# Attention with one-bank units for maxima and projections, two score pairs, and rows stacked from SBUF

## The edit

A unit is now one bank of `pair_a`, and both pairs `pair_b` hold scores in turn. A slot's maxima are two units, each with a reduce of its own. The four products of a slot run as maximum half 0, scores half 1, scores half 0, maximum half 1, and the masks follow in the same order. The projection of a chunk has four units for q and k, two for v and two for the output, at slots of their own. Query and key columns are ordered so that the rows go to `stack` straight from SBUF, with no DRAM tensor in between.

```diff
-PROJECT_SLOTS = (8, 16)
-V_SLOT = 24
-OUT_SLOT = 7
+PROJECT_SLOTS = (8, 10, 16, 18)
+V_SLOTS = (24, 26)
+OUT_SLOTS = (7, 9)
...
-        slots = [sh.pair_a, sh.pair_b[0]]
-        ps_scores = sh.pair_b[1]
+        banks = [sh.pair_a[:, 0], sh.pair_a[:, 1]]
+        ps_scores = sh.pair_b
...
-        def stack_halves(eng, which, b, mt):
-
-            eng.wait_ge(qk_lo_made, 2 * (KT * b + mt) + which + 1)
-            n = KT * b + mt
-            for s, src in enumerate((qk_hi, qk_lo)):
-                eng.dma_start(halves[which, mt, s], src[:, which, mt].bitcast(F32)).then_inc(written[which], 16)
-            eng.wait_ge(written[which], 32 * (n + 1))
...
+        def stack_rows(eng, which, b, mt):
+
+            parts = ((1, 2), (0, 1))[which], ((0,), (2,))[which]
+            made = 2 * (KT * b + mt) + which + 1
+            for src, done, to in ((qk_hi, qk_hi_made, parts[0]), (qk_lo, qk_lo_made, parts[1])):
+                eng.wait_ge(done, made)
+                for half in range(2):
+                    for part in to:
+                        at = 64 * half + HD * part
+                        eng.dma_start(stack[which][at:at + HD, b % 2, G * mt:G * (mt + 1)].bitcast(F32),
+                                      src[64 * half:64 * (half + 1), which, mt].bitcast(F32)
+                                      ).then_inc(stacked[which][mt], 16)
...
                     if unit >= 2:
                         pe.wait_ge(a_taken, unit - 1)
-                    return slots[unit % 2]
+                    return banks[unit % 2]
...
+                def project(unit, b, n):
+
+                    mt, which = n // 2, n % 2
                     ln.made(pe, b)
                     out = use(unit)
                     c = slice(mt * P, (mt + 1) * P)
-                    for which in range(2):
+                    for kt in range(KT):
+                        ins = split3(pe, out, wqk_hi[:, which, kt, c], wqk_lo[:, which, kt, c], x_hi[b % 2][:, kt],
+                                     x_lo[b % 2][:, kt], start=(kt == 0), stop=(kt == KT - 1))
+                    ins.then_inc(a_full, 1)
...
+                def max_scores(unit, m, n, half):
 
                     b, g, q, pair = m // G, m % G, n // 2, n % 2
...
                     out = use(unit)
                     end = k_end(q)
...
+                    rows = slice(64 * half, 64 * half + K_MAX)
+                    return pe.matmul(out[:, 0:end], stack[0][rows, b % 2, 2 * g + pair, q * P:(q + 1) * P],
+                                     stack[1][rows, b % 2, 2 * g + pair, 0:end], start=True, stop=not causal)
...
+                def scores_free(m, u):
+
                     if u == 0:
                         pe.wait_ge(max_stacked, 64 * (m + 1))
-                    if B_UNITS * m + u > 0:
-                        pe.wait_ge(b_taken, B_UNITS * m + u)
+                    if B_UNITS * m + u >= 2:
+                        pe.wait_ge(b_taken, B_UNITS * m + u - 1)
...
+                        scores_free(m, u)
                         if t < last_slot(b):
-                            assert unit == max_unit(b, t)
-                            max_scores(unit, G * b + (t + LAG) // 8 + 1, (t + LAG) % 8)
-                        scores(m, t % 8)
...
+                            m2, n = G * b + (t + LAG) // 8 + 1, (t + LAG) % 8
+                            max_rows(m2, n)
+                            first = max_scores(unit, m2, n, 0)
+                            scores(m, u, 1)
+                            both = scores(m, u, 0)
+                            second = max_scores(unit + 1, m2, n, 1)
+                            if causal:
+                                first = max_masked(unit, n)
+                                scores_masked(u, 1)
+                                both = scores_masked(u, 0)
+                                second = max_masked(unit + 1, n)
+                            first.then_inc(a_full, 1)
+                            both.then_inc(b_full, 1)
+                            second.then_inc(a_full, 1)
...
                 def take_max(unit, m, n):
                     q, pair = n // 2, n % 2
-                    dve.wait_ge(a_full, unit + 1)
-                    out = neg_max[:, m % 2, q].rearrange("p (h a) -> p a h", a=2)[:, pair]
-                    dve.tensor_reduce(out, slots[unit % 2][:, :, 0:k_end(q)], AX.X, ALU.max,
-                                      negate=True).then_inc(a_taken, 1)
+                    for half in range(2):
+                        j = 2 * half + pair
+                        dve.wait_ge(a_full, unit + half + 1)
+                        dve.tensor_reduce(neg_max[:, m % 2, q, j:j + 1], banks[(unit + half) % 2][:, 0:k_end(q)], AX.X,
+                                          ALU.max, negate=True).then_inc(a_taken, 1)
...
 def head_columns(w):
 
-    return w.reshape(-1, H, HD)[:, head_order()].reshape(-1, D)
+
+    return w.reshape(-1, H, HD)[:, head_order()].reshape(-1, KT, 2, HG, HD).transpose(0, 1, 2, 4, 3).reshape(-1, D)
```

More of the change, by code:

```diff
@@ L1045, in attention_phase @@
         before = LORA_UNITS if lora else 0
-        base = before + 3 + 8 + LAG
+        base = before + 2 * KT + 2 + 2 * (8 + LAG)
         def last_slot(b):
             return SLOTS - 8 - LAG if b == B - 1 else SLOTS
[L1052 to L1057, removed]
-            return n
-        def unit_at(b, t):
-            return base + sum(units_before(c, SLOTS) for c in range(b)) + units_before(b, t)
@@ L1063, in max_unit, with others_at @@
[L1063 to L1071, removed]
+        def others_at(b, t):
+            if b > 0 and t in OUT_SLOTS:
+                return 1
+            return int(b < B - 1 and (t in PROJECT_SLOTS or t in V_SLOTS))
@@ L1073, in norms_before, with unit_at, out_unit, v_unit @@
+        def unit_at(b, t):
+            n = base
+            for c in range(b + 1):
+                for at in range(SLOTS if c < b else t):
+                    n += others_at(c, at) + (2 if at < last_slot(c) else 0)
+            return n
+        def out_unit(b, half):
+            return unit_at(b + 1, OUT_SLOTS[half]) if b < B - 1 else unit_at(B - 1, SLOTS) + half
+        def v_unit(b):
+            return unit_at(b - 1, V_SLOTS[1]) if b > 0 else before + 2 * KT + 1
         def norms_before(b, t):
@@ L1184, in project, with project_v @@
                     c = slice(mt * P, (mt + 1) * P)
-                    for which in range(2):
+                    for kt in range(KT):
+                        ins = split3(pe, out, wqk_hi[:, which, kt, c], wqk_lo[:, which, kt, c], x_hi[b % 2][:, kt],
+                                     x_lo[b % 2][:, kt], start=(kt == 0), stop=(kt == KT - 1))
+                    ins.then_inc(a_full, 1)
+                def project_v(unit, b, half):
+                    out = use(unit)
+                    for q in range(2):
+                        t = slice((2 * half + q) * P, (2 * half + q + 1) * P)
@@ L1189, in project @@
                     ins.then_inc(a_full, 1)
[L1191 to L1200, removed]
@@ L1202, in max_scores, with max_rows @@
-                def max_scores(unit, m, n):
+                def max_rows(m, n):
+                    if n == 0 and m % G % 2 == 0:
+                        for which in range(2):
+                            pe.wait_ge(stacked[which][m % G // 2], 96 * (m // G + 1))
+                def max_scores(unit, m, n, half):
                     b, g, q, pair = m // G, m % G, n // 2, n % 2
-                    if n == 0 and g % 2 == 0:
-                        for which in range(2):
-                            pe.wait_ge(stacked[which][g // 2], 96 * (b + 1))
@@ L1208, in max_scores @@
                     out = use(unit)
                     end = k_end(q)
[L1210 to L1216, removed]
@@ L1217, in max_scores, with max_masked @@
-                    ins.then_inc(a_full, 1)
-                def scores(m, u):
-                    b, g, k, pair = m // G, m % G, u // 2, u % 2
+                    rows = slice(64 * half, 64 * half + K_MAX)
+                    return pe.matmul(out[:, 0:end], stack[0][rows, b % 2, 2 * g + pair, q * P:(q + 1) * P],
+                                     stack[1][rows, b % 2, 2 * g + pair, 0:end], start=True, stop=not causal)
+                def max_masked(unit, n):
+                    q = n // 2
+                    return pe.matmul(banks[unit % 2][:, q * P:k_end(q)], mask[:, 0], mask[:, 1], start=False, stop=True)
@@ L1222, in scores @@
+                def scores_free(m, u):
                     if u == 0:
                         pe.wait_ge(max_stacked, 64 * (m + 1))
-                    if B_UNITS * m + u > 0:
-                        pe.wait_ge(b_taken, B_UNITS * m + u)
+                    if B_UNITS * m + u >= 2:
+                        pe.wait_ge(b_taken, B_UNITS * m + u - 1)
+                def scores(m, u, half):
+                    b, g, k, pair = m // G, m % G, u // 2, u % 2
                     lo = q_start(k)
```

(138 more changed lines are left out.)

53 lines of the change are left out of this document (17 added, 36 removed).

## What the kernel has to compute

```python
def _L0_attn_ref(x, Wq, bq, Wk, bk, Wv, bv, Wo, bo):
    ...
    q, k, v = (proj(Wq, bq), proj(Wk, bk), proj(Wv, bv))
    scores = jnp.einsum('bhqd,bhkd->bhqk', q, k) / jnp.sqrt(jnp.float32(HD))
    ...
    scores = scores + bias                       # ALiBi
    scores = jnp.where(causal, scores, jnp.finfo(scores.dtype).min)
    attn = jax.nn.softmax(scores, axis=-1)
    ctx = jnp.einsum('bhqk,bhkd->bhqd', attn, v)
    ...
    return ctx @ Wo + bo

def _L1_attn_ref(x, Wq, bq, Bq, Aq, ...):        # no mask, no bias; q, k, v and o have low-rank updates
    ...
```

## The kernel as it stood

| | |
|---|---|
| runs | 1903.51, 1903.79, 1907.38 us; median 1903.79 us |
| profiled execution | 1910.8 us; its span 1909.0 us |
| mean granted TensorE clock | 0.843 of full |
| busy: TensorE, VectorE, ScalarE, GpSimd | 80%, 52%, 39%, 27% of the span |
| masked attention (layer 0) | about 281 to 610 us of the span |
| unmasked attention (layer 1) | about 1237 to 1611 us of the span |

### Profiler output for the unedited kernel

The page is one execution under the profiler, slowest core; times in us unless marked ns, Lnnn a source line. Parts: engine busy times, 40 slices in busy tenths (PEclk is TensorE's granted clock), DMA queues, the critical chain, the costliest instruction groups (busy, mean ns, idle before and its releaser), DMA issues. The chain is left out here.

```text
span 1909.0 us, 27540 instructions
## 1 busy us (share of the span) xinstructions
PE 1522.3 (80%) x8876; PEld 1117.5 (59%) x8876; DVE 988.5 (52%) x2066; ACT 747.4 (39%) x1167; POOL 507.8 (27%) x492
## 2 busy tenths in 40 slices
PE   4589944899999876899478999457788887978996
PEld 4579933445454355899467898333344332767995
DVE  4655544444443256645466645446756661655553
ACT  2334421343433433344343444214645554533441
POOL 2531333111121025213454212321221210551133
PEclk9689976687897776899687999867989997878998
DMA  5234427223250022344232243262250500422443
GB/s 171 91 97 155 136 86 133 57 56 80 34 112 2 1 91 94 101 150 138 87 122 74 86 153 125 57 135 57 57 110 3 111 2 9 134 76 70 157 138 105
DMA packets 111272, 174.35 MB, mean 91 GB/s; under 512 B 18145, under 2 KB 78833, under 8 KB 111137
## 3 DMA queue, kind: packets, MB, share of 16 engines
q1 hardware_dynamic: 89792, 117.50, 21.3%
q0 software_dynamic: 21344, 55.08, 11.4%
HBM read 100.56 MB, written 71.30 MB: 90 GB/s over the span
## 5 line engine op out<-in xcount | busy, mean ns | idle before, releaser
L1389 ACT ACTIVATE a_probs<-pair_b 128x1024 f32<-128x1024 f32 (+3 forms) x256 | 220.6, 862 | 239.3 <-PE pair_b L1233 140.1
L408 POOL DMA_INDIRECT f_arena<-sorted_y,f_y_idx x128 | 123.1, 961 | 364.1 <-issue 190.6
L1468 DVE TENSOR_REDUCE a_neg_max<-pair_a 128x2 f32<-128x1024 f32 (+3 forms) x134 | 135.9, 1014 | 89.5 <-PE pair_a L1216 61.6
L396 POOL DMA_INDIRECT sorted_x<-rows,f_idx x128 | 127.8, 999 | 181.5 <-DVE f_idx L768 146.1
L1229 PE MATMUL pair_b<-a_q_stack,a_k_stack 50*128 50x512 f32 (+4 forms) x512 | 125.8, 487 | 52.0 <-ACT a_probs L1389 41.9
L1468 DVE TENSOR_REDUCE a_neg_max<-pair_b 128x2 f32<-128x1024 f32 (+3 forms) x122 | 124.3, 1019 | 76.0 <-PE pair_b L1216 52.3
L68 PE MATMUL pair_a<-f_ws_hi,f_hid_hi 128*128 128x256 f32 x288 | 91.5, 318 | 65.6 <-DVE x L835 29.7
L1247 PE MATMUL bank<-a_probs,a_v_one 128*32 128x512 f32 (+3 forms) x1024 | 142.4, 635 | 0.9
L68 PE MATMUL pair_b<-f_wr_hi,f_xt_hi 128*128 x384 | 138.4, 360 | 0.0
L632 ACT ACTIVATE f_hid_hi<-f_hid 128x512 fp32r<-128x512 f32 x72 | 45.5, 631 | 223.5 <-DVE f_hid L817 223.5
L68 PE MATMUL pair_b<-x_hi,f_ws_hi 128*128 128x512 f32 x288 | 131.1, 455 | 0.0
(11 more groups left out here) (241 smaller groups left out, 3617.2 us busy)
## 6 DMA issues: line engine op xcount, KB each, us to landing
f_arena<-sorted_x SPq DMA_DIRECT2D x192, 128.0 KB, 2.1
sorted_y<-f_hid SPq DMA_DIRECT2D x96, 256.0 KB, 2.1
f_arena<-in_routed SPq DMA_DIRECT2D x32, 608.0 KB, 3.8
a_q_stack<-qk_halves SPq DMA_DIRECT2D x96, 128.0 KB, 4.3
a_k_stack<-qk_halves POOLq DMA_DIRECT2D x96, 128.0 KB, 6.3
sorted_x<-zero SPq DMA_DIRECT2D x64, 128.0 KB, 1.7
f_arena<-in_shared SPq DMA_DIRECT2D x18, 384.0 KB, 3.5
qk_halves<-a_qk_hi SPq DMA_DIRECT2D x16, 256.0 KB, 2.0
```

What stands on the lines that cost most here:

```text
L396: pool.indirect_dma_start(out=sh.sorted_x[k // HB], out_offset=bass.IndirectOffsetOnAxis(ap=idx[:, s, k:k + 1], axis=0), in_=sh.rows[:, c ...
L408: pool.indirect_dma_start(out=got[:, k % GOT, s], out_offset=None, in_=sh.sorted_y[h], in_offset=bass.IndirectOffsetOnAxis(ap=y_idx[:, s, ...
L1389: act.activation(probs[:, u % PROBS, :, lo:S], ps_scores[:, :, lo:S], ACT.Exp, scale=float(HD) ** -0.5).then_inc(b_taken, 1)
L1468: dve.tensor_reduce(out, slots[unit % 2][:, :, 0:k_end(q)], AX.X, ALU.max, negate=True).then_inc(a_taken, 1)
```

## On the chip

The kernel now needs 2.9% more time.

The changed kernel takes 1961.61 us (median of 4 runs, 1953.57 to 1976.18); the kernel before took 1905.59 us beside it (1903.51 to 1917.77). The ratio is 1.0289, 95% interval 1.0214 to 1.0364: some 55 us slower, where 22 us faster was forecast.

The account below looks back on a forecast made before the run. TensorE, working in order, was taken to set the pace in the unmasked attention, its score weight loads waiting for the exponential. Terms 10 + 10 - 3 + 5 = 22 us off gave 1882 us, range 1855 to 1910.

Parts of the forecast that it names:

- two slots of the new loop: Unmasked attention: two reduces, the second product and the product with V take about 3.2 us per two slots.
- the old chain through the exponential: Unmasked attention before the change: two slots took about 3.35 us through the exponential (1.02 us).
- the exponential's wait: Unmasked attention, 1330 to 1550 us: score weight loads wait 31.9 us; a second score pair gains at most that.
- 10 us net of the two banks: Unmasked attention: 0.1 to 0.2 us saved for each of 64 slot pairs, about 10 us off.
- 5 us for the last slots: The last 12 slots, without maxima, lose the exponential's chain: 5 us off.
- 10 for the wait through DRAM: Starts of the attentions: waits for rows through DRAM are 13.5 and 3.1 us; 10 us taken off.
- less 3 for the projections: Starts of the attentions: projections have two banks instead of two pairs, 3 us added back.
- The way to a slower time: Masked layer: two-bank stall of 0.4 us every second slot, 26 us, projections another 10; about 1917 us; slower 0.15.
- the products by turns: Masked attention: fewer switches between score and mask products, but banks reach the reduce later; about 0 in sum.
- 0.13 us more a slot: Maxima on VectorE: two reduces of 512 columns take 1.36 us where one of 1024 took 1.23.

## Review

### Why the prediction was wrong

**The main cause.** The change took the maxima's PSUM from four banks to two, and gave the other two to a second pair for the scores. With two single banks TensorE can't compute a maximum's product ahead: each bank's next product waits until VectorE has reduced the last one, and all later work in TensorE's queue stands behind it. In the unmasked attention the maxima's products waited 30.1 us for VectorE's reduces, where they had waited 2.2. A variant of the changed kernel with four banks for the maxima, one score pair and the old order of products took 1851.3 us, 0.970 of the kernel before beside it; the same program with only three of these banks in use took 1921.8 us (1.005), with only two 2072.1 us (1.080). The changed kernel took 1961.6 us (1.029) and the kernel before 1905.6 us. No other part that was undone or done alone makes the loss good or brings it about.

**How it shows inside a group.** ScalarE takes one logarithm of the softmax denominators in each group of 8 slots, so its starts give the time of each group. Two rows of the changed kernel, 17.63 us apart:

```profile
1396.51 0.60 ACT L1426 ACTIVATE a_rden<-misc 128x512 f32<-128x512 f32 x1 [1.41 <-PE misc L1270]
...
1414.14 0.60 ACT L1426 ACTIVATE a_rden<-misc 128x512 f32<-128x512 f32 x1 [1.39 <-PE misc L1270]
```

In the unmasked attention (three groups of each kind):

| kernel | groups without other units, us | groups with q and k projections, us |
|---|---|---|
| before (two pairs for the maxima) | 14.82, 14.84, 14.85 | 19.84, 21.61, 20.88 |
| changed (two banks) | 17.63, 19.84, 19.81 | 24.40, 20.68, 23.55 |
| variant, four banks | 14.84, 14.84, 14.85 | 18.04, 18.05, 18.02 |
| variant, three banks | 15.47, 15.45, 15.17 | 21.13, 22.28, 22.52 |
| variant, two banks | 17.73, 20.94, 17.45 | 25.81, 25.76, 26.34 |

The changed kernel loses 2.8 to 5.0 us in groups that have no projection in them, so the projections aren't what it hangs on.

**The step that failed.** The prediction sized two slots of the new loop at 3.2 us, against 3.35 us of the old chain through the exponential. In the middle of the unmasked attention the old one measured 3.27 us at full clock, close to the estimate; the new one 4.18 us at the same place. The sum had held two reduces, two products and the product with V, as if VectorE stood ready at its start. It doesn't: VectorE's other work sits between the reduces (there 0.96 us of waiting for ScalarE and 0.68 us for the split of the maxima, elsewhere the norms, the low halves of q and k and the output adds). At this place that stopped TensorE for 0.84 us. Without it the two slots come to 3.34 us, so the terms that the sum did hold were about right, and the wait that it left out failed it. With four banks TensorE runs on meanwhile and VectorE catches up in later slots (the maxima's products waited 0.7 us for it in the whole unmasked attention); with two, such a piece stops TensorE at the next maximum. A loop was priced by its mean, and the slack that let it run at its mean was not counted. The start of the unmasked attention, where only maxima run, shows what the lost slack costs without other work: 1.57 us a slot, where it was 1.13 before and 1.20 with the same cut reduces and four banks.

**The clock.** In the unmasked attention the granted clock fell from 0.86 to 0.82 on average. In the changed kernel's group from 1396 to 1414 us the single products show the fall. Four lines of TensorE, the products of the maxima and with V, with stalls of 0.84 and 0.34 us ahead of the fall:

```profile
1400.61 0.47 PE L1208 MATMUL pair_a<-a_k_stack,a_q_stack 48*128 48x512 f32 x1 [0.84 <-DVE a_neg_max L1493]
...
1401.95 0.47 PE L1208 MATMUL pair_a<-a_k_stack,a_q_stack 48*128 48x512 f32 x1 [0.34 <-DVE a_neg_max L1493]
...
1402.88 1.49 PE L1245 MATMUL bank<-a_probs,a_v_one 128*32 128x512 f32 x8
1404.31 0.79 PE L1208 MATMUL pair_a<-a_k_stack,a_q_stack 48*128 48x512 f32 x1
```

The granted clock is full (2.4 GHz) from 1396.4 to 1402.8 us and half (1.2 GHz) from 1403.5 to 1409. A product of the maxima that took 0.47 to 0.50 us at 2.4 GHz takes up to 0.79 at 1.2 GHz, a product with V 1.93 instead of 1.07. The fall comes after the stalls; that they cause it isn't shown by these rows. But the clock goes with the number of banks where nothing else differs: over the masked and the unmasked attention it was 0.68 and 0.77 with two banks, 0.78 and 0.86 with three, 0.85 and 0.91 with four.

How much of the loss the clock carries can be bounded. By the mean clocks, TensorE spent about 103 of the 369 us of the unmasked attention at half clock before, and 148 of 411 after. This is an estimate, and if all of that time had been doubled, the 45 us more would be 22 of the 42 us lost, at most. In the masked attention the clock rose, from 0.77 to 0.79, and 18 us were lost all the same. So the clock isn't the whole, and the 3.27 and 4.18 us are both at full clock.

**What was right.** The second score pair did take the exponential's wait away: in the unmasked attention the scores' products waited 33.1 us for it before and 1.3 after. With one score pair put back (its wait standing behind a slot's first maximum), the changed kernel took 1983.7 us, a ratio of 1.0380 (1.0324 to 1.0435) to before against 1.0289 (1.0214 to 1.0364) with two, so the pair is worth about 17 us here, not told apart from zero with certainty. The forecast had no price for the pair alone: it read at most 31.9 us from it, and 10 us net of the two banks. Its 5 us for the last slots, which have no maxima, came true and more: from the last but one of the logarithms to the last it took 13.0 us before, 8.0 after and 13.0 with one pair again in the unmasked attention, and 9.7, 5.9 and 9.4 in the masked one.

The first maximum comes about 8 us earlier, forecast 7 (10 for the wait through DRAM, less 3 for the projections): from the split of the weights to the first reduce 38.0 us before and 31.6 after in the masked attention, and to the first product 29.9 and 28.5 us in the unmasked one. The direct rows and the smaller projection units weren't separated in this. But the gain is gone by the first of the logarithms: from the split of the weights to it the kernels took 87.2 us before and 88.9 after in the masked attention, 75.9 and 88.0 in the unmasked one.

**What was feared wrongly.** The way to a slower time named the right cause, a stall on two banks, but only in the masked attention, at 26 us, with another 10 for the projections, and it was not taken as the forecast. The masked one lost 18 us, but the unmasked one, where a gain was forecast, lost 42. In the unmasked attention the products' waits for the split of q and k went from 9.6 us in 6 to 11.1 us in 12, hardly more. Two reduces of one bank in place of one of two banks, alone in the kernel before, took 1911.5 us, ratio 1.0009 (0.9972 to 1.0046): no cost that can be seen. And the products by turns, set at about 0 in the masked attention, help: with the old order put back into the changed kernel it took 2050.1 us, and 66 of the 93 us by which its profiled run was longer lay in the masked attention.

**A rule beside it.** The Trainium skill, Perfetto Trace Analysis, section Matmuls, has independent products rotate through different PSUM banks so that ScalarE or VectorE empties one while the next is filled. The runs agree, and show how many: two in rotation leave VectorE 0.28 us idle in every slot of the bare loop, three none there, and over the whole kernel three took some 67 us more than four. The Trainium skill, on the same page, section Matmul Optimizations, asks that all 8 banks be used; both kernels do, at 1906 and 1962 us, so here the allotment decides and not the count.

**What stays open.** The four-bank variant is some 57 us faster than the kernel before by its ratio of 0.970, though its plain groups take the same time, and though the scores' products wait 30.4 us for the exponential in the unmasked attention again. Its groups with projections gain 1.8 to 3.6 us, and its clock is higher: 0.85 and 0.91 over the two attentions, 0.77 and 0.86 before. Worked out as above, that could be the whole of the gain, an estimate of 57 us at most; the shares of finer units, direct rows and the clock weren't separated. Nor is it shown how fewer banks lower the clock.

### What to carry to other kernels

Before moving buffers from one ring to another, ask of both rings how many results the producer may be ahead, and of the consumer's whole queue, not of the mean time of its work on this ring. A ring of two single buffers was too short here even where the consumer did nothing else (1.57 us a slot against 1.20 with four), and more so where it did. With the same count of PSUM banks, smaller units in a deep ring (four single banks, 1851.3 us) served this kernel better than a second buffer for the other ring (1961.6 us), though the other ring's wait came back.

### What the runs showed of the hardware

Reduces of 512 columns from PSUM that follow one another start every 0.60 us though each is recorded with 0.68 us: two of them come every 1.20 us, against 1.13 us for one of 1024 columns recorded with 1.21. From the durations the prediction took 0.13 us more a slot; by the distance between starts it is 0.07, and the kernel before, with its reduces cut in two, shows nothing of it.

The order of four products in TensorE's queue was worth some 80 us by the ratios on two banks (2050.1 against 1961.6 us), with the same products, banks and pairs; most of it lay in the masked attention, where the granted clock differed too (0.68 and 0.79).
